# First attention layer: projection groups every four tiles, half-groups ahead of the scores, and four base groups beside the last head

### What does this kernel compute?

```python
xn = layernorm(x)
q, k, v = xn @ Wq + bq, xn @ Wk + bk, xn @ Wv + bv       # 16 heads of 64
s = layernorm(softmax(causal(q k' / 8)) v @ Wo + bo)
nodes = {-1: xn}
for c in range(6):                                       # 8 heads of 128 in each node
    q = ew[c, 0] * (nodes[c - 1] @ We[eq] + be[eq])      # the "base" of node c
    ...
    nodes[c] = act_w[c] * mha(q, k, v) + q
out = x + s * silu(layernorm(nodes[5]))
```

### Which lines change?

Groups start at tile offsets 4, 12, 16, 20, 24, 28, 32 and 36 of a head and no longer at 0, 5, 10, ..., 35. The halves stand two tiles apart and no longer one, each between the values of a pair and the next scores; the norm stays three tiles behind the start. VectorE takes the result of a group one iteration later and the maximum of the norm at the head of its iteration. Four groups of node 0's base (what the dense tiles `pq` 8 and 9 made) are put at tiles 300, 304, 308 and 312, and these two tiles are taken out of the dense stage, which now has 4 tiles of `pq` and no longer 8 ahead of `y`.

```diff
-    HEAD_GROUPS = [("k", 0), ("q", 2), ("k", 1), ("q", 3), ("k", 2), ("k", 3), ("q", 4), ("q", 5)]
+    HEAD_GROUPS = [("q", 2, 4), ("k", 0, 12), ("q", 3, 16), ("k", 1, 20), ("k", 2, 24), ("k", 3, 28), ("q", 4, 32),
+                   ("q", 5, 36)]
...
-                out.append((what, 40 * h + 5 * n))
+                out.append((what, 40 * h + at))
...
+    FIRST_BASE, BASES = 300, 4
+    bases = {FIRST_BASE + 4 * n: ("b", 4 + n // 4, n % 4) for n in range(BASES)}
+    base_tiles = [8 + n for n in range(BASES // 2)]
+    rest = [i for i in range(16) if i not in base_tiles]
...
-    dense["l"] = ([("pq", i) for i in range(8)] + [("y", i) for i in range(16)] +
-                  [("pq", i) for i in range(8, 16)] + node_head(0))
+    dense["l"] = ([("pq", i) for i in rest[:4]] + [("y", i) for i in range(16)] +
+                  [("pq", i) for i in rest[4:]] + node_head(0))
...
+            def base(at, half):
+
+                what = bases[at]
+                _, do, tb = what
+                if at == FIRST_BASE and half == 0:
+                    t.wait_ge(qnx.sem, qnx[("l", last_group[1], last_group[2])])
+                    t.wait_ge(wl["v"].sem, wl["v"][("We0", 3)])
+                elif half == 0:
+                    t.wait_ge(bse.sem, bse[bases[at - 4]])
+                for kc in range(4 * half, 4 * half + 4):
+                    m = t.matmul(pF, wt("v", kc, do * 128, 128), fch(XN, kc, tb * QW, QW),
+                                 start=(kc == 0), stop=(kc == 7))
+                if half:
+                    bsm.tell(m, what)
...
-                for at in (i - 0, i - 1, i - 3,):
+                for at in (i - 0, i - 2, i - 3,):
...
-                    c0, c1 = {0: (0, 4), 1: (4, 8), 3: (0, 0)}[i - at]
+                    c0, c1 = {0: (0, 4), 2: (4, 8), 3: (0, 0)}[i - at]
...
+                if i >= 0 and i % 2 == 0:
+                    portion(i)
+                for half in range(2):
+                    if i - 2 * half in bases:
+                        base(i - 2 * half, half)
                 if i + 1 < n:
                     scores(i + 1)
-                if i >= 0:
+                if i % 2:
                     portion(i)
...
-                if i >= 2 and i - 2 in starts:
-                    kind, h, b = starts[i - 2]
-                    if kind == "q":
-                        q_out(("l", h, b))
-                    else:
-                        k_out(("l", h, b), h, b)
-                if 1 <= i <= n:
-                    if is_diag(*seq[i - 1]):
-                        mask(i - 1)
-                    elif seq[i - 1][1] % 2:
-                        quad_part(i - 1)
                 if i >= 4 and i - 4 in starts:
                     kind, h, b = starts[i - 4]
                     if kind == "q":
                         q_length(("l", h, b))
                     else:
                         k_length(("l", h, b), h, b)
+                if i >= 3 and i - 3 in starts:
+                    kind, h, b = starts[i - 3]
+                    if kind == "q":
+                        q_out(("l", h, b))
+                    else:
+                        k_out(("l", h, b), h, b)
+                if i >= 3 and i - 3 in bases:
+                    what = bases[i - 3]
+                    v.wait_ge(bsm.sem, bsm[what])
+                    bse.tell(v.tensor_scalar(fch(Bof[0], what[1], what[2] * QW, QW), pF,
+                                             beT[:, what[1]:what[1] + 1], None, ALU.add), what)
+                if 1 <= i <= n:
+                    if is_diag(*seq[i - 1]):
+                        mask(i - 1)
+                    elif seq[i - 1][1] % 2:
+                        quad_part(i - 1)
```

More of the change, by code:

```diff
@@ L225, in l_groups @@
         for h in range(8):
-            for n, (kind, b) in enumerate(HEAD_GROUPS):
+            for kind, b, at in HEAD_GROUPS:
                 if h == 7 and (kind == "k" or b >= 4):
@@ L334, in build_nc @@
     bmm, bev = tally("k_bias_mm"), tally("k_bias")
+    bsm, bse = tally("base_mm"), tally("base_evict")
+    for what in bases.values():
+        bsm.mark(what)
+        bse.mark(what)
     def is_diag(u, p):
@@ L579, in dense_section @@
                         if first and nxt == 0:
-                            for j in range(8):
+                            t.wait_ge(bse.sem, bse[list(bases.values())[-1]])
+                            for j in rest:
                                 wait_tile(t, (sec, "pq", j))
@@ L585, in dense_section @@
                                 wait_tile(t, (sec, "F", j))
-                        if first and nxt < 2:
+                        if first and nxt == 1:
                             for j in range(12, 16):
@@ L644, in dense_section @@
                         t.wait_ge(k_slices(nxt)[0].sem, k_slices(nxt)[0][(nxt, 0)])
-                        for j in range(12, 16):
+                        for j in rest if nxt == 0 else range(12, 16):
                             wait_tile(t, (sec, "pq", j))
@@ L673, in attention_l @@
             starts = {at: what for what, at in l_groups()}
+            last_group = l_groups()[-1][0]
+            def base(at, half):
[11 more added lines that the diff above has]
+                    bsm.tell(m, what)
             def scores(i):
```

### What did one profiled run look like?

One profiled execution on the slowest core, in us unless ns is written; L12 is line 12 of the kernel. 1 busy time (PEld: TensorE's weight loads), 2 busy tenths in 40 slices (PEclk: granted clock), 3 DMA queues, 4 the chain that ended last, 5 costly groups with the idle time before them and its releaser, 6 DMA issues.

```text
span 4119.7 us, 69128 instructions; the slowest of 8 cores (4115.1 to 4119.7 us)
## 1 busy us (share of the span) xinstructions
PE 3900.5 (95%) x20317; PEld 1718.1 (42%) x20317; DVE 2254.7 (55%) x4640; ACT 2610.7 (63%) x2961; POOL 125.1 (3%) x177
## 2 busy tenths in 40 slices
PE   6888899999999999999999999999999999999996
PEld 3222234444444444444444444444444443444433
DVE  4567641666623666425666236665246664256666
ACT  3678843888805889216889008886128893149995
POOL 1000000000000000000000000000000000000001
PEclk9999999999999999999999999999999999999998
DMA  7300115213144012354031353031250041400416
GB/s 149 42 1 1 22 44 87 32 16 52 32 81 61 18 24 38 85 85 66 16 56 27 103 67 48 17 51 27 62 82 15 19 89 33 87 11 6 81 33 103
DMA packets 188759, 202.73 MB, mean 49 GB/s; under 512 B 131718, under 2 KB 131894, under 8 KB 187704
## 3 DMA queue, kind: packets, MB, share of 16 engines
q0 software_dynamic: 47824, 99.63, 16.9%
q1 hardware_dynamic: 140352, 98.59, 10.4%
q10 hardware_dynamic: 232, 0.10, 0.0%
HBM read 234.98 MB, written 62.91 MB: 72 GB/s over the span
## 4 chain that ended last, share of the span: by engine, by line
PE 77%; issue 10%; ACT 8%; DVE 3%; DMA 1%; ACTq 0%; DVEq 0%; POOL 0%; POOLq 0%
PE pt L623 15%; PE pt L826 13%; PE pt L597 11%; PE pt L844 11%; PE pt L525 9%; PE pt L533 6%; ACT att L1093 5%; PE pt L932 3%; PE pt L630 3%; PE pt L695 1%; ACT lnt L1049 1%; PE pt L718 1%; ACT slots L1093 1%; DMA wu<-aWv 1%; PE pt L860 1%
## 5 line engine op out<-in xcount | busy, mean ns | idle before, releaser
L1093 ACT ACTIVATE att<-pt,negM 128x1024 bf16<-128x1024 f32 x1536 | 1647.2, 1114 | 446.0 <-PE pt L826 236.7
L826 PE MATMUL pt<-qh,kh 128*128 128x512 bf16 x3072 | 912.3, 379 | 59.7 <-ACT att L1093 55.4
L844 PE MATMUL pt<-att,slots 128*128 128x512 bf16 x3072 | 912.9, 379 | 4.3 <-ACT att L1093 2.5
L1488 DVE TENSOR_TENSOR tre<-att 128x1024 bf16<-128x1024 bf16 x768 | 528.6, 688 | 252.5 <-ACT att L1093 231.9
L826 PEld LDWEIGHTS pt<-qh,kh 128*128 128x128 bf16 x3072 | 283.1, 97 | 466.0 <-issue 168.2
L525 PE MATMUL pt<-slots,wx 128*128 128x512 bf16 x1792 | 460.9, 380 | 2.2 <-DVE stat L1369 1.1
L1491 DVE TENSOR_TENSOR tre<-tre 128x1024 bf16<-128x1024 bf16 x576 | 398.7, 692 | 61.8 <-DVE tre L1488 2.3
L844 PEld LDWEIGHTS pt<-att,slots 128*128 128x128 bf16 x3072 | 276.3, 97 | 297.5 <-issue 12.4
L533 PE MATMUL pt<-slots,ksl 128*128 128x512 bf16 x1536 | 390.7, 378 | 0.0
L1026 ACT ACTIVATE slots<-pt,beT 128x1024 bf16<-128x1024 f32 x56 | 62.5, 1115 | 509.3 <-PE pt L623 509.3
L1093 ACT ACTIVATE slots<-pt,negM 128x1024 bf16<-128x1024 f32 (+1 forms) x320 | 297.6, 986 | 89.8 <-PE pt L695 73.4
(11 more groups left out here) (180 smaller groups left out, 3445.5 us busy)
## 6 DMA issues: line engine op xcount, KB each, us to landing
slots<-n_sp SPq DMA_DIRECT2D x40, 512.0 KB, 14.3
wv<-fWe POOLq DMA_DIRECT2D x24, 512.0 KB, 18.8
wx<-fWq POOLq DMA_DIRECT2D x24, 512.0 KB, 8.8
wu<-fWv POOLq DMA_DIRECT2D x24, 512.0 KB, 14.8
wu<-fWo POOLq DMA_DIRECT2D x24, 512.0 KB, 10.6
n_sp<-slots SPq DMA_DIRECT2D x24, 512.0 KB, 2.6
wek_sp<-fWe POOLq DMA_DIRECT2D x5, 2048.0 KB, 30.3
wv<-fWk POOLq DMA_DIRECT2D x20, 512.0 KB, 8.8
```

The costliest lines, as they stand in the source:

```text
L826: m = t.matmul(out[:, r * 512:(r + 1) * 512], kh[:, hb * T + kc * 128:hb * T + (kc + 1) * 128], qbuf(u), start=True, stop=True)
L844: m = t.matmul(pO[ui % 2], sl(Aof[tag], kc * 1024 + h * 128, 128), a[:, r * 512:(r + 1) * 512], start=(kc == 0), stop=(kc == 15))
L1093: exd.tell(s.activation(a, src, AF.Exp, bias=negM[:, nm:nm + 1], scale=0.125 if tag == "l" else 1.0), (u, p))
L1488: trd.tell(v.tensor_tensor(part if k else whole, tile(i - 1), tile(i), ALU.add), seq[i])
```

### How long did it take before?

| What | Before |
| --- | --- |
| Median of 3 runs | 4121.38 us |
| The profiled execution | 4121.21 us, span 4119.7 us |
| TensorE (PE) busy | 3900.5 us, 95% |
| ScalarE (ACT) busy | 2610.7 us, 63% |
| VectorE (DVE) busy | 2254.7 us, 55% |
| Dense matmuls of 128x512 (L623, weights wu) | 280.3 us for 1280 |
| Granted clock from 500 to 550 us, and from 530 to 545 us | 0.86 and 0.61 |

### Faster or slower?

Change in run time: +1.3%.

The changed kernel takes 4173.6 us against 4121.2 us; the ratio is 1.0127, 95% interval 1.0110 to 1.0144. It is slower by 52 us. Four cores ran at a lower clock in the profiled execution, so all rows from here on are from core 4, on the undisturbed other die (span 4172.6 us; 4115.1 us before), and times are medians of undisturbed runs.

A forecast was written before the change was run, and what follows sets the result against it. No engine was taken as full in the causal attention: waits bound it, with one serial chain tightened. 4121 + 25 (seven heads) - 8 (end) = 4138 us; predicted 4136 us, between 4100 and 4165.

The forecast's parts named there:

- the serial chain of a group: Causal attention: from a group's second half through bias, square, norm and maximum, 1.54 plus 1.26 us, before the next writes `pF`.
- The length of the chain: Short four-tile intervals of the causal attention: 5.8 to 6.2 us each; six in a head, 35 to 37 us.
- The delay behind VectorE's tile sum: In a group's chain: VectorE's 0.69 us sum of the tile pair lies ahead of the bias, delaying it by up to 0.4.
- the other 16 tiles of a head: Tiles outside the six short intervals, 12 of them diagonal: about 16 us of ScalarE alone, put at 17.5.
- The head of the kernel before: Causal attention before the change: a head takes 50 us, from ScalarE's 48 instructions, or 6.25 us for each group.
- The clock in the causal attention: Causal attention: the clock was taken as full.
- The gain at the end: Last head and dense stage: 32 dense matmuls less, 7 us, and a higher clock, 1 or 2 us; 8 in the sum.
- The other side: Causal attention: the chain hides behind the exponentials, a head falls to 46 us, the kernel to about 4085 us.

### Why was the prediction right in its mechanism and wrong in its size?

The forecast was slower, by 15 us (4136 us, range 4100 to 4165); measured were 52 (4173.6 us), outside the range.

**The main cause is the serial chain of a group, as forecast.** A group may start only after the group before it has been projected in two halves, evicted, squared, summed by the norm matmul and reduced to its maximum. With groups four tiles apart and halves two tiles apart this chain is longer than the work: short intervals last 5.7 to 6.4 us at full clock, though TensorE works under 5 us in each. When the norm and its maximum, and with them the end of the chain, were left out of the changed kernel, it took 4104.9 us, 69 us less. The same omission in the kernel before gave no difference that can be told from zero (4117.3 us, ratio 1.0000, 0.9985 to 1.0015), of which a lower clock hid some 10 us. With the halves put together, which takes a pair of values from between them and puts it behind them, the changed kernel took 4135.5 us, and its short intervals 5.1 to 6.0 us. With the halves moved behind the scores, which leaves the chain as it is, it took 4163.6 us and kept intervals of 6.0 to 6.2 us.

**Most of the chain's waiting is at the norm, not at the shared bank.** The forecast closed the chain at the half bank: the next group waits for the maximum. That wait is there in 30 groups from 150 to 500 us, but it is 9.1 us in all. TensorE waits four times as long, 37.5 us, at the norm, which its program puts one tile behind the second half and whose squares are not ready by then; with the halves behind the scores it is 60.1 us there and none for the maximum, at nearly the same interval. So giving the norm a bank of its own would by these waits give back little, and moving the norm further behind its second half might give more. Neither was run.

The Trainium skill, Perfetto Trace Analysis, section Identifying Performance Opportunities, says that a gap which keeps repeating on the engine that should be full can mean too little PSUM for the next tile. The trace agrees in a small part: all groups share one half bank, and TensorE waits for its release 9.1 us of 350; the larger repeating gap, 37.5 us, is for the squares.

**The length of the chain was right.** The forecast added 5.8 to 6.2 us for a short interval from single durations; measured were 5.7 to 6.4 at full clock (one of 6.5), and 36.5 us for six of them, against the 35 to 37 forecast. The delay behind VectorE's tile sum, put at up to 0.4 us, is there: the second half began at 299.85 and ended about 1 us later, and the eviction began at 301.26, when the 0.69 us sum was done.

**The step that failed is the size of the other 16 tiles of a head**, put at 17.5 us since ScalarE alone was thought to need about 16. They took 21.7 us (10.15 and 11.57), so 4.2 us more per head, 29 us in seven heads. Taking the groups out of eight diagonal tiles gave nothing back: by the starts of their scores the same 16 tiles took 21.2 us in the kernel before and 22.0 in the changed one. ScalarE did not set their time in either: it worked 15.5 us of 21.0 before, and 15.3 of 21.7 after, where TensorE worked 15.9. With the halves together they still took 21.1 us; without the norm 19.2 to 20.2. So the norm explains about 2 of the 4.2 us. What holds the rest was not isolated; the timeline after shows one part, the scores behind a half that runs at half the clock:

```profile
325.76 1.49 PE L542 MATMUL pt<-slots,wv 128*128 128x512 bf16 x3 [0.33 <-issue]
327.18 0.95 PE L721 MATMUL pt<-qh,kh 64*128 64x512 bf16 x4
328.00 3.19 ACT L1124 ACTIVATE slots<-pt,negM 128x1024 bf16<-128x1024 f32 x3 [3.63 <-PE pt L721]
```

ScalarE waits 3.63 us there.

**Three smaller terms were off.** The head of the kernel before was read as 50 us, from the 48 ScalarE instructions of a 50 us window, and is 51.7, which is 12 us too much loss forecast in seven heads. The clock in the causal attention was taken as full and was 0.94 from 150 to 500 us; a short interval that met such a dip took 7.7 us at a mean clock of 0.78, so that the six short ones come to about 38 us and not 36, 14 us in seven heads. The dips also lie in the 16 tiles, whose second stretch has 10.72 us at full clock and 11.57 at 0.89: a head put together from stretches at full clock takes 57.4 us and not 59.9. The gain at the end was put at 8 us, 7 of dense matmuls and 1 or 2 of clock. The 7 came. The clock could give nothing on this core, which had 0.98 from 530 to 545 us already before (the 0.61 was read on core 1), and with the base groups alone the last head ended 3.9 us later; that kernel took 4117.4 us, ratio 0.9993 (0.9981 to 1.0005). The forecast's own sum was 4138 us, set down as 4136; with the measured terms it is 4138 + 29 - 12 + 14 + 4 = 4173 us.

**The other side did not come.** It was that the chain hides behind the exponentials and a head falls to 46 us; a head took 59.9. The place of the halves, ahead of the scores or behind them, is worth 10 us at most, and in the wrong direction: behind them was faster, with a clock of 0.98 and not 0.94.

### What carries over to other kernels?

When work that shares one buffer is moved closer together, add up its chain from one use of the buffer to the next (every producer, eviction and check that reads it, with what stands ahead of each in its engine's queue) and compare it with the new spacing; the busy shares don't show it. Then look at which link the engine really stands: here it was less the reuse of the buffer than an instruction placed in TensorE's program before its operand was ready. And don't count what is won between: a stretch freed of this work ran no faster here than it had with it, and wide intervals did not make up for narrow ones. A link can be tested by leaving it out of both kernels: if only the changed one gets faster, the link is the cause. Compare the granted clock of the two as well, since a lower one can hide a part of the gain.

### What did the runs show of the hardware that was not expected?

- TensorE's granted clock fell with no long pause. In the changed kernel no idle gap of TensorE was longer than 1.5 us from 150 to 500 us, and the clock was 0.94 there (0.93 from 200 to 250 us, with TensorE busy 38.99 of 50 us), against 1.00 in the kernel before. The two levels are seen in single rows: four projections last 1.04 us at 2.4 GHz and 1.89 us at 1.2 GHz.
- The order of two short VectorE operations can decide how long TensorE waits. With the maximum behind the tile sums TensorE waited for it 48.4 us in 350; with the maximum first, and the first half ahead of the scores, 10.1. The Trainium skill, Perfetto Trace Analysis, section Tensor Engine Instruction, says that VectorE and ScalarE take their work strictly first in, first out. The trace agrees: the maximum, whose norm matmul began at 277.76, ran at 279.90, behind two sums of 0.69 us.
